# A batched cross-attention and feed-forward kernel: the opening's sums over partitions on TensorE, key weights ahead of the rows, wq measured by products, wo's low halves in later steps

**Profile.** One profiled execution on the slowest core, in us unless ns is written; L12 is line 12 of the kernel. 1 busy time (PEld: TensorE's weight loads), 2 busy tenths in 40 slices (PEclk: granted clock), 3 DMA queues, 4 the chain that ended last, 5 costly groups with the idle time before them and its releaser, 6 DMA issues. The chain is left out here.

```text
span 1445.6 us, 28612 instructions
## 1 busy us (share of the span) xinstructions
PE 1344.5 (93%) x11410; PEld 909.7 (63%) x11410; DVE 1150.0 (80%) x1891; ACT 1026.9 (71%) x1587; POOL 47.4 (3%) x212
## 2 busy tenths in 40 slices
PE   1869999999999999999999999999999999967998
PEld 1536676667666776667666766676667766744555
DVE  6876888887877887788878888878778777866878
ACT  4657876787678767876678767876687666756756
POOL 0000000000000001000010001000000000000000
PEclk9979999999999999999999999999999999989999
DMA  7136576766665676657665767566756577786343
GB/s 289 64 51 102 95 160 100 139 110 155 114 134 104 114 156 131 120 106 158 117 125 111 160 109 129 116 152 112 133 111 113 100 144 162 134 175 173 77 112 96
DMA packets 502959, 182.96 MB, mean 127 GB/s; under 512 B 480700, under 2 KB 483516, under 8 KB 501548
## 3 DMA queue, kind: packets, MB, share of 16 engines
q1 hardware_dynamic: 502828, 181.14, 62.0%
HBM read 46.94 MB, written 13.89 MB: 42 GB/s over the span
## 5 line engine op out<-in xcount | busy, mean ns | idle before, releaser
L741 ACT ACTIVATE late<-late,linv 112x974 f16<-112x974 f32 x240 | 260.2, 1105 | 108.9 <-DMA late<-late 90.9
L954 DVE TENSOR_REDUCE mx<-sc 112x2 f32<-112x1948 f32 x128 | 279.6, 2184 | 57.9 <-PE sc L656 54.4
L732 ACT ACTIVATE late<-sc,nbias,scales 112x974 f32<-112x974 f32 x240 | 276.7, 1160 | 42.5 <-DVE late L965 26.5
L965 DVE SCALAR_TENSOR_TENSOR late<-late,linv 112x974 f16<-112x974 f32 x240 | 286.0, 1228 | 22.3 <-ACT late L741 21.5
L579 PE MATMUL pj<-w_all,xt 128*128 128x256 f16 x1024 | 280.7, 274 | 0.5 <-DVE v L940 0.5
L580 PE MATMUL pj<-w_all,xt 128*128 128x256 f16 x1024 | 280.2, 274 | 0.0
L581 PE MATMUL pj<-w_all,xt 128*128 128x256 f16 x1024 | 280.1, 274 | 0.0
L579 PE MATMUL pj<-xt,w_all 128*128 128x487 f16 (+1 forms) x768 | 259.0, 337 | 7.1 <-issue 4.2
L580 PE MATMUL pj<-xt,w_all 128*128 128x487 f16 (+1 forms) x768 | 257.8, 336 | 0.0
L581 PE MATMUL pj<-xt,w_all 128*128 128x487 f16 (+1 forms) x768 | 257.2, 335 | 0.0
L673 PE MATMUL ob<-late,v 128*64 128x224 f16 x3072 | 160.7, 261 | 9.5 <-issue 8.4
(11 more groups left out here) (204 smaller groups left out, 1833.5 us busy)
## 6 DMA issues: line engine op xcount, KB each, us to landing
rows<-in_ctx SPq DMA_DIRECT2D x7, 1280.0 KB
late<-late SPq DMA_TRANSPOSE x240, 4.7
rows<-in_x SPq DMA_DIRECT2D x8, 448.0 KB, 7.4
x_res<-in_x SPq DMA_DIRECT2D x8, 448.0 KB, 3.9
x_scratch<-x_res SPq DMA_DIRECT2D x8, 448.0 KB, 4.2
xn_scratch<-x_res SPq DMA_DIRECT2D x8, 448.0 KB, 4.2
rows<-xn_scratch SPq DMA_DIRECT2D x8, 448.0 KB, 7.0
w_all<-x_scratch SPq DMA_DIRECT2D x1, 3584.0 KB, 16.9
```

Of the source, the lines that this page charges most:

```text
L732: nc.scalar.activation(probs_of(ts)[0:QT, a, :].rearrange("q (n k) -> q n k", n=2), sc[0:QT, a, :, 0:KH], ACT.Exp, bias=nbias[0:QT, a:a + ...
L741: nc.scalar.activation(parts_of(ts)[0:QT, a, 0, 0:KEYS], probs_of(ts)[0:QT, a, :], ACT.Copy, scale=linv[0:QT, a:a + 1]).then_inc(p_hi_done, 1)
L954: nc.vector.tensor_reduce(mx[0:QT], sc[0:QT, :, :, 0:KH], AX.XY, ALU.max).then_inc(mx_ready, 1)
L965: nc.vector.scalar_tensor_tensor(parts_of(ts)[0:QT, a, 1, 0:KEYS], probs_of(ts)[0:QT, a, :], linv[0:QT, a:a + 1], parts_of(ts)[0:QT, a, 0, ...
```

**Timings so far.**

- median of three runs: 1447.93 us
- profiled execution, its span: 1447.59 us, 1445.6 us
- TensorE matmul busy: 1344.5 us (93%)
- VectorE busy: 1150.0 us (80%)
- ScalarE busy: 1026.9 us (71%)
- TensorE busy in the first, second and third slice of 36 us: 10%, 80%, 60% (digits 1, 8, 6)

**Computes.**

```python
# 8 batches: 750 context rows and 224 latent rows of 512; 16 heads of 64
kv_rows = layer_norm(ctx) * ln1_w + ln1_b
lat = (layer_norm(layernorm(x)) * ln2_w + ln2_b) * (1 + cond) + cond
q = lat @ Wq.T
k, v = split(concat(kv_rows, lat) @ Wkv.T)
x = x + (softmax(q @ k.T / 8) @ v) @ Wo.T
# then a feed-forward on all 1,792 rows, width 1,408, with activations
# and weights rounded to 8-bit steps:
xq = fake_quant(layernorm(x))
h = fake_quant(silu(xq @ Qgate.T) * (xq @ Qup.T))
out = x + h @ Qdown.T
```

**Patch.** The order of the loads puts wk ahead of the rows. The maximum over partitions of the modulation vectors and the sum over partitions for wk become a product with a matrix of ones on TensorE. wq is measured by the sum of its squares: TensorE multiplies each 128x128 fp32 block of wq by itself, adds up all 32 products in one bank, and VectorE sums its diagonal. ScalarE takes wk's high halves from VectorE. The low halves of wo are made in steps 2 and 3 and not ahead of step 0; ScalarE's wait for them moves to the first V unit that overwrites raw wo.

```diff
+O_LOW_AT = {2: (0, 1), 3: (2, 3)}
...
+        top_spread_0, k_sums, q_gram = sc[:, 0, 0, 0:P], sc[:, 0, 1, 0:C], sc[:, 1, 0, 0:P]
...
                 sp.dma_start(vec[:], vectors).then_inc(vec_loaded, 16)
+                for c in range(C):
+                    sp.dma_start(raw["k"][:, c, :], wk[:, c, :]).then_inc(raw_loaded["k"][c], 16)
...
-                for c in range(C):
-                    sp.dma_start(raw["k"][:, c, :], wk[:, c, :]).then_inc(raw_loaded["k"][c], 16)
                 for k, w in (("q", wq), ("v", wv), ("o", wo)):
                     sp.dma_start(raw[k], w).then_inc(raw_loaded[k][0], 16)
...
-                pool.wait_ge(top_ready, 1)
-                nc.gpsimd.partition_all_reduce(top_all[:], top[:], P, REDUCE.absmax).then_inc(top_shared, 1)
-                for k, how in (("k", REDUCE.add), ("q", REDUCE.absmax), ("v", REDUCE.add), ("o", REDUCE.add)):
-                    pool.wait_ge(measured[k], C)
+                for k, n in (("q", 1), ("v", C), ("o", C)):
+                    pool.wait_ge(measured[k], n)
                     own = "kqvo".index(k)
-                    nc.gpsimd.partition_all_reduce(w_sums_all[:, own, :], w_sums[:, own, :], P, how).then_inc(shared[k], 1)
+                    nc.gpsimd.partition_all_reduce(w_sums_all[:, own, 0:n], w_sums[:, own, 0:n], P, REDUCE.add).then_inc(shared[k], 1)
...
+                def share_sums():
+
+                    pe.wait_ge(measured["k"], C)
+                    nc.tensor.matmul(k_sums, t["ones"][:], w_sums[:, 0, :], start=True, stop=True).then_inc(shared["k"], 1)
+
+                def multiply_q(c):
+
+                    pe.wait_ge(raw_loaded["q"][0], 16)
+                    for n in range(INNER // P):
+                        block = raw["q"][:, c, n * P:(n + 1) * P]
+                        ins = nc.tensor.matmul(q_gram, block, block, start=(c == 0 and n == 0), stop=(c == C - 1 and n == INNER // P - 1))
+                    ins.then_inc(q_multiplied, 1)
+
                 pe.wait_ge(ident_ready, 1)
-                for u in words(OPENING, 0):
-                    use(u)
+                pe.wait_ge(consts, 2)
+                pe.wait_ge(top_ready, 1)
+                nc.tensor.matmul(top_spread_0, t["ones"][:], t["spread"][:], start=True, stop=True).then_inc(top_shared, 1)
+                share_sums()
+                multiply_q(0)
+                first_units("X00 X10 X20")
+                multiply_q(1)
+                first_units("X30")
+                multiply_q(2)
+                first_units("X01")
+                multiply_q(3)
+                first_units("X11 X21 X31 K00 K10 K20 K01 K11 Q0 Q1 Q2 Q3 V00 V10 V20 V01")
...
+                        if b == 0 and quarter >= 2:
+                            act.wait_ge(ready["o"], C)
...
                 sum_squares("k", 0, 1, 2, 3)
+                high_weights("k", 0, 1, 2, 3)
                 first_normed(0, 2)
                 act.wait_ge(affine_ready, 1)
                 others("X00 X10 X20 X30", 0)
                 first_normed(4, 6)
                 others("X01 X11 X21 X31 K00 K10", 0)
-                sum_squares("v", 0, 1)
-                others("K20", 0)
-                sum_squares("v", 2, 3)
-                others("K01", 0)
-                high_weights("v", 0, 1)
-                others("K11", 0)
-                high_weights("v", 2, 3)
-                others("Q0 Q1 Q2 Q3", 0)
-                sum_squares("o", 0, 1, 2, 3)
+                sum_squares("v", 0, 1, 2, 3)
+                others("K20 K01", 0)
+                high_weights("v", 0, 1, 2, 3)
+                others("K11 Q0 Q1 Q2 Q3", 0)
+                sum_squares("o", 0, 1)
                 others("V00", 0)
+                sum_squares("o", 2, 3)
+                others("V10", 0)
                 high_weights("o", 0, 1)
-                others("V10", 0)
+                others("V20", 0)
                 high_weights("o", 2, 3)
-                others("V20 V01", 0)
+                others("V01", 0)
                 act.wait_ge(clips_shared, 1)
                 nc.scalar.activation(clip_exp[:], clip_all[:], ACT.Exp, scale=-1.0).then_inc(clips_exped, 1)
-                act.wait_ge(ready["o"], C)
...
-                def largest_weight(*pieces):
+                def mask_q():
 
                     own = "kqvo".index("q")
-                    dve.wait_ge(raw_loaded["q"][0], 16)
-                    for c in pieces:
-                        nc.vector.tensor_reduce(w_sums[:, own, c:c + 1], raw["q"][:, c, :], AX.X, ALU.max,
-                                                apply_absolute_value=True).then_inc(measured["q"], 1)
+                    dve.wait_ge(q_multiplied, C)
+                    nc.vector.tensor_tensor(q_squares[:], q_gram, ident[:], ALU.mult).then_inc(q_masked, 1)
+                    dve.wait_ge(q_masked, 1)
+                    nc.vector.tensor_reduce(w_sums[:, own, 0:1], q_squares[:], AX.X, ALU.add).then_inc(measured["q"], 1)
 
...
+                def scale_by_squares(k):
+
                     own = "kqvo".index(k)
                     dve.wait_ge(shared[k], 1)
-                    c.link(nc.vector.tensor_reduce(col(SPARE + 1), w_sums_all[:, own, :], AX.X, ALU.max))
-                    power_of(1 + own, col(SPARE + 1)).then_inc(scaled[k], 1)
-                    dve.wait_ge(scaled[k], 1)
-
-                def scale_by_squares(k):
-
-                    own = "kqvo".index(k)
-                    dve.wait_ge(shared[k], 1)
-                    c.link(nc.vector.tensor_reduce(col(SPARE), w_sums_all[:, own, :], AX.X, ALU.add))
-                    c.link(nc.vector.tensor_scalar(col(SPARE + 1), col(SPARE), 1e-30, None, ALU.max))
+                    if k == "q":
+                        total = w_sums_all[:, own, 0:1]
+                    else:
+                        total = col(SPARE)
+                        c.link(nc.vector.tensor_reduce(total, k_sums if k == "k" else w_sums_all[:, own, :], AX.X, ALU.add))
+                    c.link(nc.vector.tensor_scalar(col(SPARE + 1), total, 1e-30, None, ALU.max))
...
-                    nc.vector.tensor_reduce(top[:], flat, AX.X, ALU.max, apply_absolute_value=True).then_inc(top_ready, 1)
+                    c.link(nc.vector.tensor_reduce(top[:], flat, AX.X, ALU.max, apply_absolute_value=True))
+                    dve.wait_ge(ident_ready, 1)
+                    nc.vector.tensor_scalar(t["spread"][:], ident[:], top[:], None, ALU.mult).then_inc(top_ready, 1)
                     dve.wait_ge(top_shared, 1)
+                    c.link(nc.vector.tensor_reduce(top_all[:], top_spread_0, AX.X, ALU.max))
                     c.link(power_of(E_ACT, top_all[:]))
...
+                        if k == 1:
+                            scale_by_squares("k")
                         dve.wait_ge(first_rows[k], 16)
...
-                first_normed()
-                scale_by_squares("k")
-                split_weights("k", 0)
-                others("X00", 0)
-                split_weights("k", 1)
-                others("X10", 0)
-                split_weights("k", 2)
-                others("X20 X30", 0)
-                split_weights("k", 3)
-                largest_weight(0)
+                first_normed(1, 3)
+                low_weights("k", 0)
+                first_normed(5, 7)
+                low_weights("k", 1)
+                others("X00 X10", 0)
+                low_weights("k", 2)
+                others("X20", 0)
+                low_weights("k", 3)
+                others("X30", 0)
+                mask_q()
                 others("X01", 0)
-                largest_weight(1)
+                scale_by_squares("q")
+                split_weights("q", 0)
                 others("X11", 0)
-                largest_weight(2)
-                others("X21", 0)
-                largest_weight(3)
-                others("X31 K00", 0)
-                scale_by_largest("q")
-                split_weights("q", 0)
-                others("K10 K20", 0)
-                split_weights("q", 1, 2)
+                split_weights("q", 1)
+                others("X21 X31 K00", 0)
+                split_weights("q", 2)
+                others("K10", 0)
+                split_weights("q", 3)
+                score_scales()
+                others("K20", 0)
+                scale_by_squares("v")
                 others("K01", 0)
-                scale_by_squares("v")
-                split_weights("q", 3)
+                low_weights("v", 0, 1)
                 others("K11", 0)
-                low_weights("v", 0, 1)
+                low_weights("v", 2)
                 others("Q0", 0)
-                low_weights("v", 2)
-                others("Q1", 0)
                 low_weights("v", 3)
                 dve.wait_ge(ready["v"], C)
                 nc.vector.memset(xt[:, 1, :, :, KEYS:KP], 0.0)
-                others("Q2 Q3 T0+ T1+ T2+ T3+ V00", 0)
+                others("Q1 Q2 Q3 T0+ T1+ T2+ T3+ V00 T4+ T5+", 0)
                 scale_by_squares("o")
```

(35 more changed lines are left out.)

**Outcome.** Change in run time: -0.38%.

| | before | after |
|---|---|---|
| median of 20 runs | 1451.01 us (1446.79 to 1452.96) | 1444.97 us (1443.4 to 1448.72) |
| ratio to before, 95% interval | | 0.9962 (0.9954 to 0.9969) |
| profiled execution, its span | 1447.59 us, 1445.6 us | 1445.82 us, 1444.0 us |
| VectorE busy | 1150.0 us | 1144.1 us |
| TensorE matmul busy | 1344.5 us | 1348.0 us |

The kernel became faster by 0.38%, about 5.5 us of 1451 by the ratio (the two medians differ by 6.0 us). The forecast was 9 us, with faster by over 0.5% as the likeliest case; the time of 1444.97 us lies at the upper edge of its range, as before measured 1451.01 us in 20 runs and not 1447.93.

What follows compares the result with a forecast made beforehand. The prediction took VectorE's work ahead of the first row maximum, at 81.62 us, as the bound, with any shift reaching the end whole. 12.8 + 2 - 4 - 2 gave about 9 us less: 1439 us, range 1432.5 to 1445.

Steps and rivals of the forecast that it cites:

- faster by over 0.5%: Total time: the likeliest of three cases, chance 0.66, against 0.30 within 0.5% and 0.04 slower by over 0.5%.
- VectorE sets the first row maximum, and a shift there reaches the end whole: First 81.6 us: VectorE is late, taking the maximum at 81.62 us without idle time; any shift reaches the end whole.
- 12.8 us less on VectorE are 12.8 us less for the first maximum: Ahead of the first maximum: VectorE loses wk's high halves (3.0 us), wq's maxima (4.8 us) and wo's low halves (5.0 us).
- About 2 us from row statistics that no longer wait for GpSimd: Opening: row statistics skip GpSimd's reduction, which ran at 12.13 us; rows land behind key weights, so about 2 us gained.
- The wq products cost 8 to 16 us of TensorE and 4 us of the path: Opening: 32 fp32 products at 0.25 to 0.5 us each, partly in idle time; first key product 2 to 3 us later.
- 2 us of 5 given back in steps 2 and 3: Steps 2 and 3: wo's low halves return where VectorE stood idle 2.47 us ahead of a maximum; 2 us charged.
- The strongest way to slower: products four times a transpose and the key products near 58 us: Opening: products take 0.93 us each, 30 us in all; the first maximum slips about 6 us, for 1454 us.

**Why the direction was right and the size too large.**

The main cause: the gain is the move of wo's low halves out of VectorE's list ahead of the first row maximum. Put alone into the kernel before, the move gave a ratio of 0.9953 (0.9938 to 0.9969), no less than the whole change's 0.9962 (0.9954 to 0.9969). Everything else in the change, without the move, gave 0.9988 (0.9975 to 1.0002), which can't be told from nothing, though up to a quarter of a per cent isn't ruled out.

- *VectorE sets the first row maximum, and a shift there reaches the end whole.* Right for the kernel before, and in the main: the maximum moved from 81.62 to 77.92 us, the lead was 4.64 us at step 15, the end of the first batch, and the time fell by 5.5 us of 1451. "Whole" is too strong: with the move alone the first maximum was 0.14 us earlier than with the whole change and step 15 was 2.35 us earlier.

- *12.8 us less on VectorE are 12.8 us less for the first maximum.* This is the step that failed. VectorE's operations were indeed taken away, but a sum of removed work is worth only as much as lies between the late engine and the next one, and here that was less than half of 12.8 us. In the kernel before, the last scores of the first step ended at 76.06 us and ScalarE's last V high halves at 76.71 us, against a first maximum at 81.62:

```profile
75.69 0.37 PE L656 MATMUL sc<-k_hi,q_lo 64*112 64x487 f16 x2
```

```profile
75.65 1.06 ACT L724 ACTIVATE v<-pj 128x512 f16<-128x512 f32 x2
```

  Of the 5.0 us of wo's low halves, the move alone turned 3.84 into an earlier maximum; then VectorE waited for ScalarE. With the whole change it waited 1.80 us for the high half of the last V unit, which ScalarE began at 76.42 us, behind high halves of wo. With those last two high halves put behind the V unit and the clips' exponential, the first maximum came 35.76 us after the first key product and not 36.91; in that run the scores ended at 76.52 us and the maximum began at 76.69, so less work on VectorE or ScalarE behind the projections had nearly no more to give there. The 7.8 us of wk's high halves and wq's maxima did not come on top: the first maximum is at 77.78 us with the move alone and at 77.92 us with all of it. That is a gain and a loss that cancel. From the first key product to the first maximum it took 39.27 us with the move alone and 36.91 us with the whole change, but the first key product itself started at 41.01 us and not at 38.51. Which part of the change shortened that stretch was not tested. Without the move, the rest brought the first maximum forward by 1.21 us.

- *About 2 us from row statistics that no longer wait for GpSimd.* Wrong. The wait for the reduction went, and a wait for the loads took its place: VectorE stood 5.33 us idle for the first rows, which now follow wk, and the last operation on the rows' constants started at 22.68 us, 0.82 us later than before. Instead of gaining 2 us the opening lost 0.82 here.

- *The wq products cost 8 to 16 us of TensorE and 4 us of the path.* The length was right: 3.75 us and three times about 1.95 us are 9.6 us. The first key product started 2.16 us later, within the 2 to 3 us forecast; without the products (wq scaled by the sum for wk) it started at 38.75 us and the first maximum came 2.05 us earlier. So the charge of 4 us was about twice too high. The Trainium skill, in FP8 and Floating Point Precision, under TensorE Precision Notes, says that true fp32 takes four passes through the array; four passes of 128 columns at 2.4 GHz, one column a cycle (487 columns took 0.21 us here), would be an estimated 0.21 us a product. The trace agrees at the higher clock: 1.95 us for eight, 0.24 us each, with 0.12 us for a transpose beside it (1.48 us for twelve).

- *2 us of 5 given back in steps 2 and 3.* Too high. The lead over the kernel before was 5.00 us at step 1 and 4.90 us at step 5, with all four low halves made; over the changed kernel with the halves put back ahead of step 0 it was 3.74 us at step 1, 3.54 us at step 5 and 4.01 us at step 15. About 0.2 us were given back by step 5, and nothing by step 15.

- *The strongest way to slower: products four times a transpose and the key products near 58 us.* It did not happen; at the same clock they took two times a transpose (0.24 us against 0.12), and the key products began at 41.01 us.

One term wasn't in the sum at all, which had the change act on the time up to the first maximum only. With the earlier first maximum TensorE's idle time before the scores of step 1 was 1.12 us and not 3.16, and the scores then ran at the full clock, 1.44 us long and not 2.68; the first to second maximum took 6.49 us and not 7.79. With wo's halves back ahead of step 0 it took 7.74 us. That is 1.2 to 1.3 us of the gain, and luck as far as the forecast goes: the first maximum alone moved 3.70 of the 9 us.

**What to carry to other kernels.**

Before adding up work taken off a late engine, look for the entries that this engine would wait for next and when they come: here ScalarE's last V high halves and TensorE's last scores ended 4.9 and 5.6 us ahead of the old first maximum, so 12.8 us of relief paid 3.7. Work that is needed only later (wo's low halves) is worth moving out of an opening. The rest of the change, with its faster measures of what is needed at once, added nothing to that here: what it saved behind the first key product it lost ahead of it. When loads change places, ask what now waits for the transfer that went back.

**What was not expected of the hardware.**

TensorE's clock fell around idle times of a few us in the middle of the kernel: the scores of step 1 ran at the lower level (1.2 GHz, a pair of products each 0.41 us, granted clock 0.60 and 0.50 from 85 to 90 us) after 3.16 us of idle time and after 3.74 us, and at the higher (2.4 GHz, 0.21 us, granted 1.00) after 1.12 us. The Trainium skill, in TensorE: Matmul & The Clock Gate, under What's actually happening, has it that "the default state is throttled, and activity releases the throttle"; these three rows agree. The wq products show the same: the first eight took 3.75 us after 10.53 us of idle time, the next eight 1.95 us.

The idle time just before does not settle the level alone. The key products came 0.41 us apart at first before the change, after 0.64 us of idle time, and with it, after 2.98 us. When wo's last high halves were put last in ScalarE's list, the first two followed each other at 0.22 us after the same 2.98 us, and only then fell to 0.41 us:

```profile
40.93 0.38 PE L582 MATMUL pj<-xt,w_all 128*128 128x487 f16 x1 [2.98 <-DVE xt L960]
41.15 0.43 PE L583 MATMUL pj<-xt,w_all 128*128 128x487 f16 x1
41.37 0.61 PE L584 MATMUL pj<-xt,w_all 128*128 128x487 f16 x1
41.78 0.61 PE L582 MATMUL pj<-xt,w_all 128*128 128x487 f16 x1
```

So the faster clock that the wq products had reached did not carry through the key products.
